# Columns laid end to end without padding rows, and a last chunk of 320 rows in place of 384

### What is the reference?

```python
h = tok_weights[positions(x)]                     # (128, 128, 256)
h = h + attention(layernorm(h))                   # 16 heads of 16, softmax over axis 0, out_proj
n = layernorm(h)
y = sum(top6 of softmax(n @ router) * (silu(n @ w_gate[e]) * (n @ w_up[e])) @ w_down[e])
h = h + y + (silu(n @ ws_gate) * (n @ ws_up)) @ ws_down
```

### What was edited?

Column b takes b + 2 rows in the list in place of the next even number. The list then has 8384 rows in place of 8448, still in 22 chunks, of which the last has 8384 - 21 * 384 = 320. In this last chunk gate, up, silu, the product and the two splits (and the split of the context) go over 320 columns; projection, router, transposes, down products and everything by tiles of 128 rows stay as they are. Columns now start at odd offsets too, in PSUM and in ctxT. The number of batches and of picks stays the same. The single-row product of the last column writes one column in place of two.

```diff
-OFFSET = [sum(even(i + 2) for i in range(b)) for b in range(NB + 1)]
-ROWS = OFFSET[NB]
+OFFSET = [sum(i + 2 for i in range(b)) for b in range(NB + 1)]
 CT = 3
 C = CT * P
-NC = ROWS // C
+NC = -(-OFFSET[NB] // C)
+ROWS = NC * C
+C_LAST = OFFSET[NB] - C * (NC - 1)
...
+        def rows_in(c):
+
+            return C_LAST if c == NC - 1 else C
...
-                        last = mm(bank[6 + k][:, o - 2:o], m129[:, k * P:(k + 1) * P], ones16, start=True, stop=True)
+                        last = mm(bank[6 + k][:, o - 1:o], m129[:, k * P:(k + 1) * P], ones16[:, 0:1], start=True, stop=True)
...
-                o = bank[2 * (j % 2) + which][:, 0:C]
+                n = rows_in(c)
+                o = bank[2 * (j % 2) + which][:, 0:n]
                 for k in range(K):
                     at = ((2 * j + which) * K + k) * P
-                    last = split3(o, (wgu_hi[:, at:at + P], wgu_lo[:, at:at + P]), (xT_hi[:, par, k, :], xT_lo[:, par, k, :]),
+                    last = split3(o, (wgu_hi[:, at:at + P], wgu_lo[:, at:at + P]), (xT_hi[:, par, k, 0:n], xT_lo[:, par, k, 0:n]),
                                   k == 0, k == K - 1)
...
-                A(sg[:, j % 2, :], bank[2 * (j % 2)][:, 0:C], ACT.Silu).then_inc(silu_done, 1)
+                A(sg[:, j % 2, 0:rows_in(c)], bank[2 * (j % 2)][:, 0:rows_in(c)], ACT.Silu).then_inc(silu_done, 1)
...
-                A(hid_hi[:, (10 * par + j) % 4, :], hid[:, j % 2, :], ACT.Copy).then_inc(hhi_done, 1)
+                A(hid_hi[:, (10 * par + j) % 4, 0:rows_in(c)], hid[:, j % 2, 0:rows_in(c)], ACT.Copy).then_inc(hhi_done, 1)
...
-                V.tensor_tensor(hid[:, j % 2, :], bank[2 * (j % 2) + 1][:, 0:C], sg[:, j % 2, :], ALU.mult).then_inc(hid_done, 1)
+                n_rows = rows_in(c)
+                V.tensor_tensor(hid[:, j % 2, 0:n_rows], bank[2 * (j % 2) + 1][:, 0:n_rows], sg[:, j % 2, 0:n_rows], ALU.mult).then_inc(hid_done, 1)
...
-                G.tensor_tensor(hid_lo[:, slot, :], hid[:, j % 2, :], hid_hi[:, slot, :].bitcast(F32), ALU.subtract).then_inc(hlo_done, 1)
+                slot, n = (10 * par + j) % 4, rows_in(c)
+                G.tensor_tensor(hid_lo[:, slot, 0:n], hid[:, j % 2, 0:n], hid_hi[:, slot, 0:n].bitcast(F32), ALU.subtract).then_inc(hlo_done, 1)
```

More of the change, by code:

```diff
@@ L48, in even @@
     return n + n % 2
-OFFSET = [sum(even(i + 2) for i in range(b)) for b in range(NB + 1)]
-ROWS = OFFSET[NB]
+OFFSET = [sum(i + 2 for i in range(b)) for b in range(NB + 1)]
 CT = 3
 C = CT * P
-NC = ROWS // C
-assert NC * C == ROWS and NC % 2 == 0
+NC = -(-OFFSET[NB] // C)
+ROWS = NC * C
+C_LAST = OFFSET[NB] - C * (NC - 1)
+assert NC % 2 == 0
 GB = 8
@@ L94, in row_table @@
 def row_table():
-    r = np.concatenate([np.minimum(np.arange(even(b + 2)), NPOS - 1) for b in range(NB)])
-    r = np.concatenate([r, np.zeros(C, r.dtype)])
+    r = np.concatenate([np.arange(b + 2) for b in range(NB)])
+    r = np.concatenate([r, np.zeros(ROWS + C - OFFSET[NB], r.dtype)])
     return np.ascontiguousarray(r.reshape(-1, P).T.astype(np.int32))
@@ L992, in ctx_high @@
                 after(act, proj_done, 3 * c)
-                A(ctx_hi[:, :, :], ctxT[:, :, bass.ds(c * C, C)], ACT.Copy).then_inc(ctxhi_done, 1)
+                n = rows_in(c)
+                A(ctx_hi[:, :, 0:n], ctxT[:, :, bass.ds(c * C, n)], ACT.Copy).then_inc(ctxhi_done, 1)
             def columns_out(g):
@@ L1485, in ctx_low @@
                 after(pool, ctxhi_done, c + 1)
-                G.tensor_tensor(ctx_lo[:, :, :], ctxT[:, :, bass.ds(c * C, C)], ctx_hi[:, :, :].bitcast(F32), ALU.subtract).then_inc(ctxlo_done, 1)
+                n = rows_in(c)
+                G.tensor_tensor(ctx_lo[:, :, 0:n], ctxT[:, :, bass.ds(c * C, n)], ctx_hi[:, :, 0:n].bitcast(F32), ALU.subtract).then_inc(ctxlo_done, 1)
             pool.wait_ge(count2_sb, 1)
@@ L1546, in hid_low @@
                 after(pool, hhi_done, 10 * c + j + 1)
-                slot = (10 * par + j) % 4
-                G.tensor_tensor(hid_lo[:, slot, :], hid[:, j % 2, :], hid_hi[:, slot, :].bitcast(F32), ALU.subtract).then_inc(hlo_done, 1)
+                slot, n = (10 * par + j) % 4, rows_in(c)
+                G.tensor_tensor(hid_lo[:, slot, 0:n], hid[:, j % 2, 0:n], hid_hi[:, slot, 0:n].bitcast(F32), ALU.subtract).then_inc(hlo_done, 1)
             def chunk(c, par, first=False, last=False):
```

### Where does the old version spend its time?

How to read it: one execution, slowest core, us unless ns; L and a number is a source line. 1 busy time by engine, 2 the same in 40 slices (tenths; PEclk the granted TensorE clock), 3 DMA queues, 4 the chain that set the end, 5 groups by cost and what they waited for, 6 DMA issues and landing times.

```text
span 895.0 us, 17991 instructions
## 1 busy us (share of the span) xinstructions
PE 879.0 (98%) x6374; PEld 850.6 (95%) x6374; DVE 702.2 (78%) x1729; ACT 325.6 (36%) x727; POOL 535.8 (60%) x576
## 2 busy tenths in 40 slices
PE   8799999999999999999999999999999999999998
PEld 6699899999999999999999999999999999999998
DVE  5878677887887878878878778788788787787875
ACT  3668533333333333332332332333333333323322
POOL 6447454666666656666566566666665665666643
PEclk9999999999999999999999999999999999999999
DMA  8900010222122221221221212212212212122112
GB/s 296 360 31 1 21 34 19 47 86 73 53 83 59 65 85 39 80 82 44 84 71 54 83 46 80 84 42 83 78 48 83 69 56 83 43 82 78 48 67 71
DMA packets 33421, 66.96 MB, mean 75 GB/s; under 512 B 4722, under 2 KB 23796, under 8 KB 32948
## 3 DMA queue, kind: packets, MB, share of 16 engines
q1 hardware_dynamic: 23300, 39.77, 11.9%
q0 software_dynamic: 9312, 25.44, 10.6%
q10 hardware_dynamic: 720, 0.59, 0.3%
HBM read 31.96 MB, written 33.82 MB: 73 GB/s over the span
## 4 chain that ended last, share of the span: by engine, by line
PE 91%; DVE 2%; issue 0%; ACT 0%; DVEq 0%
PE psum L693 28%; PE psum L694 27%; PE psum L695 27%; PE psum L812 3%; PE psum L680 2%; PE psum L725 2%; PE psum L735 1%; PE psum L737 1%; DVE region L1348 1%; PE psum L795 0%; DVE region L1371 0%; PE psum L816 0%; DVE region L1387 0%; DVE region L1345 0%; DVE region L1350 0%
## 5 line engine op out<-in xcount | busy, mean ns | idle before, releaser
L1548 POOL TENSOR_TENSOR hid_lo<-region,hid_hi 128x384 fp32r<-128x384 f32 x220 | 223.9, 1018 | 242.3 <-ACT hid_hi L1052 241.6
L693 PE MATMUL psum<-xT_hi,wgu_hi 128*128 128x384 f32 x880 | 295.8, 336 | 0.0
L694 PE MATMUL psum<-xT_lo,wgu_hi 128*128 128x384 f32 x880 | 295.4, 336 | 0.0
L695 PE MATMUL psum<-xT_hi,wgu_lo 128*128 128x384 f32 x880 | 295.3, 336 | 0.0
L1052 ACT ACTIVATE hid_hi<-region 128x384 fp32r<-128x384 f32 x220 | 115.7, 526 | 408.7 <-DVE region L1371 408.7
L693 PE MATMUL psum<-wdn_hi,hid_hi 128*128 128x256 f32 x660 | 192.5, 292 | 1.7 <-DVE region L1387 1.0
L695 PE MATMUL psum<-wdn_hi,hid_lo 128*128 128x256 f32 x660 | 185.8, 282 | 0.0
L694 PE MATMUL psum<-wdn_lo,hid_hi 128*128 128x256 f32 x660 | 185.6, 281 | 0.0
L693 PEld LDWEIGHTS psum<-xT_hi,wgu_hi 128*128 128x128 f32 x880 | 165.7, 188 | 0.3 <-ACT ctxT L1010 0.3
L694 PEld LDWEIGHTS psum<-xT_lo,wgu_hi 128*128 128x128 f32 x880 | 165.7, 188 | 0.0
L695 PEld LDWEIGHTS psum<-xT_hi,wgu_lo 128*128 128x128 f32 x880 | 165.2, 188 | 0.0
(11 more groups left out here) (192 smaller groups left out, 1025.2 us busy)
## 6 DMA issues: line engine op xcount, KB each, us to landing
out<-region SPq DMA_DIRECT2D x20, 768.0 KB, 3.3
compact_rows<-keep SPq DMA_DIRECT2D x1, 8448.0 KB, 25.6
compact_rows<-region SPq DMA_DIRECT2D x21, 256.0 KB, 2.2
ctxT<-in_w_ffn SPq DMA_DIRECT2D x3, 1280.0 KB, 11.6
compact_rows<-region SPq DMA_DIRECT2D x21, 128.0 KB, 1.7
region<-compact_rows,out_idx POOLq DMA_INDIRECT x125, 3.3
region<-biased_rows,table_idx POOLq DMA_INDIRECT x66, 2.7
region<-in_w_qk SPq DMA_DIRECT2D x2, 512.0 KB, 8.4
```

The costliest lines, as they stand in the source:

```text
L693: mm(o, lhs[0], rhs[0], start=start, stop=False)
L694: mm(o, lhs[0], rhs[1], start=False, stop=False)
L695: return mm(o, lhs[1], rhs[0], start=False, stop=stop)
L1548: G.tensor_tensor(hid_lo[:, slot, :], hid[:, j % 2, :], hid_hi[:, slot, :].bitcast(F32), ALU.subtract).then_inc(hlo_done, 1)
```

### What were the times without the change?

| | before |
|---|---|
| median time | 897.25 us |
| profiled execution, its own time | 896.86 us |
| its span | 895.0 us |
| PE busy | 879.0 us, 98% |
| PE weight loads busy | 850.6 us, 95% |
| DVE busy | 702.2 us, 78% |
| POOL busy | 535.8 us, 60% |
| ACT busy | 325.6 us, 36% |
| TensorE share of the chain that ended last | 91% |
| mean granted TensorE clock | 0.998 |

### Did it help?

The edit hardly moved the run time (-0.48%).

The kernel after takes 892.39 us, median of 6 runs (891.71 to 895.01), against 897.25 us before: a ratio of 0.9952 with a 95% interval of 0.9936 to 0.9968. Timed again later with 12 runs beside 17 of the kernel before, it is 893.74 us against 897.10 us, a ratio of 0.9960 (0.9947 to 0.9974). It is faster, by about 4 us.

The account below looks back on a forecast made before the run. TensorE, busy for 98% of the span, was taken to bound the kernel where the change acts; 3.3 - 0.4 + 0.3 = 3.2 us saved gave 894.0 us, range 892.5 to 895.9 us.

Parts of the forecast that it names:

- 120 products give back 0.028 us each, 3.3 us: Last chunk's gate and up matmuls on TensorE, 384 to 320 columns: 64 columns cost 0.028 us, 120 matmuls return 3.3 us.
- A longer wait at the router's selection loses 0.4 us: Down product at 864.39: TensorE arrives 1.2 us sooner, VectorE's stretch starts 0.7 us sooner and saves 0.1; 0.4 us lost.
- The last wait shrinks by about 0.3 us: TensorE's 0.62 us wait at 886.67 for the last block's multiply and split: steps shrink by a sixth at most, returning 0.3 us.
- The sum, 3.2 us: Whole gain: 3.3 us from narrow matmuls, minus 0.4 at the router's selection, plus 0.3 at the end.
- Only TensorE counts: Last chunk: TensorE, almost without a gap, sets the time by columns streamed; other engines matter only at two waits.
- Two waits shift: Only the waits at the router's selection (0.4 us lost) and at the end (0.3 us returned) alter the gain.
- Odd starts cost nothing: Attention stage: unchanged, as score products already write at column 129 of a bank, 295 ns against 275 ns for transposes.
- The costly alternative: Transposes or ScalarE's copies pay for odd starts: half of some 200 transposes at 0.11 us add 11 us, about 905; slower 0.05.
- From 897.25 us: Whole kernel: the time before, from which the 3.2 us gain was taken to forecast 894.0 us.

### Why the prediction came out so

The prediction said 894.0 us, within 892.5 to 895.9 us: 3.2 us less, by narrower gate and up products on TensorE in the last chunk. The main cause is that, and it is shown: with the padded list of before and the last chunk narrowed to 320 columns all the same (64 rows then go without the feed-forward part) the kernel took 892.55 us and its last chunk 35.40 us, as in the whole change (892.39 and 35.39 us); with the packed list and the last chunk at 384 columns the last chunk took 38.57 us, as before (38.58), and the kernel 895.88 us, not to be told from before (ratio 0.9981 to 1.0002). The first timing's median lies 0.1 us below the range, and the second one's, 893.74 us, in it.

Point by point:

- *120 products give back 0.028 us each, 3.3 us.* They gave 0.027 us, 3.2 us: 0.174 us from start to start at 384 columns, 0.147 us at 320. The Trainium skill, "TensorE: Matmul & The Clock Gate", section "Back-to-back issue gap", puts the isolated gap of a matmul of N columns at N / 2.4 + 2.5 ns; an estimate from it is 26.7 ns for 64 columns, and the trace's 27 ns agrees, while the distance from one start to the next is some 11 ns more than that formula (174 against 162.5 ns at 384).
- *A longer wait at the router's selection loses 0.4 us.* The right place and sign, but over-sized. The wait grew by 0.18 us there (the gap beyond the product's own time went from 0.49 to 0.67 us), and about 0.1 us went at a down product just before (859.76 us). VectorE saved more than was counted: beside the shorter product, one of its instructions in that stretch took 0.93 us in place of 1.07 us. It has the same shape in both, and runs beside GpSimd's split of the hidden values: for 0.85 us of its time before, for 0.71 us after, where that split is narrower too. The difference is the same 0.14 us; no run tests this by itself.
- *The last wait shrinks by about 0.3 us.* It did: from 0.62 to 0.36 us.
- *The sum, 3.2 us.* The last chunk became 3.19 us shorter (38.58 to 35.39 us). The terms as measured, 3.2 - 0.3 + 0.26, come to within 0.1 us of it; that the predicted terms gave the same sum is partly luck, as one was 0.1 us too high on the gain and one 0.1 us too high on the loss.
- *Only TensorE counts.* Too short. With only TensorE's products narrow the last chunk took 36.31 us, 0.92 us more than with all narrow. Of these, 0.46 us were lost as TensorE then reached two down products before GpSimd had split their input (1.03 us for 384 columns, 0.89 us for 320), 0.20 us at the router's selection on VectorE, and 0.24 us at the wait before the last down products. With only the element-wise work narrow it took 38.10 us. The prediction counted the element-wise work with 0.3 us at the one wait at the end and 0.1 us at the router; it also had to shrink for TensorE's gain to come through.
- *Two waits shift.* A third one did, which the prediction left out: in the chunk ahead of the last, by 0.24 us. GpSimd splits the last chunk's context there, 640 columns in place of 768 (two halves of 320 and of 384 rows). The rows below show this split, the instruction of VectorE's selection in that chunk, and the down product behind the selection with the product ahead of it.
- *Odd starts cost nothing.* True: the 144 transposes of the main batches took 21.7 us and 275 ns each before and after. ScalarE's copies of the batches after took 554 ns for 459 columns and 554 ns for 460. The costly alternative, 11 us for odd starts, did not happen.
- *From 897.25 us.* This is the step that missed by most. The sum was taken from a median of three runs, as if an execution's start were always the same. It is not: the kernel before, timed in 35 more executions, was at a mean granted clock of 1.00 in 15 (median 895.7 us), at 0.998 in 15 (897.2 us) and at 0.996 in 5 (898.8 us). The first runs of before, 896.65 to 898.73 us, all lie above what executions at 1.00 took (895.2 to 896.2 us); three of the six first runs of after were at 1.00. So the first medians, 4.9 us apart, hold the change and a different draw of starts. At equal clock the two kernels are 3.5 to 3.6 us apart (892.1 against 895.7 us, 893.8 against 897.4 us, 895.5 against 899.0 us).

The rows on the third wait, of before:

```profile
819.45 1.84 POOL L1486 TENSOR_TENSOR ctx_lo<-ctxT,ctx_hi 128x768 fp32r<-128x768 f32 x1
825.81 1.44 DVE L1348 TENSOR_TENSOR region<-region 128x192 f32<-128x192 f32 x1
829.13 0.34 PE L695 MATMUL psum<-xT_hi,wgu_lo 128*128 128x384 f32 x1
829.46 0.36 PE L693 MATMUL psum<-wdn_hi,hid_hi 128*128 128x256 f32 x1
```

And of after:

```profile
818.26 1.57 POOL L1495 TENSOR_TENSOR ctx_lo<-ctxT,ctx_hi 128x640 fp32r<-128x640 f32 x1
824.62 1.08 DVE L1355 TENSOR_TENSOR region<-region 128x192 f32<-128x192 f32 x1
827.94 0.33 PE L700 MATMUL psum<-xT_hi,wgu_lo 128*128 128x384 f32 x1
828.11 0.28 PE L698 MATMUL psum<-wdn_hi,hid_hi 128*128 128x256 f32 x1
```

From 829.13 to 829.46 TensorE takes 0.33 us before, from 827.94 to 828.11 0.17 us after, and the restart after a wait costs it another 0.07 us. From the router products of that chunk to those of the next it is 35.31 us before and 35.06 us after. A second trace of before has 35.30 us; the other traces of kernels with the narrow split have 35.06 to 35.08 us, the one with the last chunk at 384 columns and the one with the padded list among them. Of the change's parts these two kernels share only that split, which makes it the likely cause; no run has it at 384 rows with all else narrow.

So the last chunk's 3.19 us and these 0.24 us make 3.4 of the 3.5 to 3.6 us between executions of equal clock. What stays open is the last 0.1 to 0.2 us; executions of before at a clock of 1.00 lie between 895.2 and 896.2 us among themselves.

### What carries over to other kernels?

Where one engine is busy almost without gaps, columns that hold nothing are worth about their streaming time (here 3.2 us, and the last chunk gave 3.19 us), and it can be read from two widths in the trace: the distance between starts, not the length of one matmul. Narrow all stages that hand a tile on, not only the one that sets the pace: here TensorE alone brought 2.27 us, the element-wise stages alone 0.48 us, and both 3.19 us. Follow a narrower stage into the work beside it too: the shorter split of the context moved a wait of another chunk. Before trusting a difference of half a per cent between two medians, compare the stretches of the two traces one by one, and executions of equal clock.

### What did the hardware show that was not expected?

TensorE's clock drops to half (0.50) for some microseconds in the first 40 us in some executions and not in others, in kernels with and without the change, and not always at the same place: at 12 to 14 us in the first trace of before, behind a wait of 1.80 us for weights; at 36 to 38 us in a later one of before and in one of after, where short bursts with gaps go ahead (TensorE was busy for 0.85 us of the 2 us from 32 to 34 us in that trace of before). In the first trace of after, 0.71 us of the same 2 us were busy, and the clock stayed at 1.00; and with only the element-wise work narrow TensorE waited 2.07 us for the same weights, and its clock stayed at 1.00 from 8 to 14 us. So the gap alone does not decide it, and what does stays open. An execution's time follows: the kernel before took 895.7, 897.2 and 898.8 us at mean clocks of 1.00, 0.998 and 0.996. The Trainium skill, "TensorE: Matmul & The Clock Gate", section "What's actually happening", calls the warm-up at a kernel's start run-variable; the traces here show drops some microseconds later that vary from run to run too, at 12 to 14 us in one of before and at 36 to 38 us in another.
